# Four stages of a twelve-stage decoder: a bank for the norm, a bank for the peaks, and a new order of steps in the expert retrieval

## The chip, the cores and the metric

The kernel runs on one core of a Trainium2 chip. The metric is the device time of one execution in microseconds (us). It is the median over several runs. The profile is of one further execution.

## The reference

A decoder of four layers, each with a self-attention, a cross-attention and a feed-forward part, all on `x` of 16 batches x 128 tokens x 128 features. Each part is added to `x` after a layer norm. The change touches four of the twelve parts.

- L1's self-attention (L1a in the kernel): 16 heads of 64, with a window mask, a mix of the heads, and an output projection.
- L1's and L3's cross-attentions (L1x, L3x): 16 heads of 8, unmasked.
- L3's feed-forward part (L3f), a retrieval of experts:

```python
q = (xn @ w_q.T).reshape(b, n, 2, h, kd).transpose(2, 0, 1, 3, 4)
sim = jnp.einsum('pbnhd,hkpd->pbnhk', q, keys)          # 2 sides, 8 heads, 32 keys
s, i = jax.lax.top_k(sim, 8)
all_scores = (sx[..., :, None] + sy[..., None, :]).reshape(b, n, h, 64)
scores, pk = jax.lax.top_k(all_scores, 8)                # 8 of the 64 sums a head
o = jnp.einsum('bnd,bnhkd->bnhk', inputs, key_in[idx])
o = gelu(o) * softmax(scores)
return jnp.einsum('bnhk,bnhkd->bnd', o, key_out[idx])
```

## The kernel before

Every part is a stage with its own block of instructions. A stage writes a program for each engine out by hand, batch after batch, and the engines meet only at semaphores. So each engine's order is the order of the text, and a wait holds everything behind it on its engine.

**L1a, `mixed_attention`.** A step n is half a batch (8 heads). TensorE's order in a step is: `turn` (transposes the weights of the step two before into T[0] and T[1]), `scores`, `query` for two steps on (into bank G), `gathered`, `project`, `key` for two steps on (into G), and in every second step `norm`, which transposes the normalised block of a batch two on, also in G (L1378). ScalarE empties G each time: `take_projected` (L1445) and `take_norm` (L1453, which writes `zs`). `free` makes TensorE wait until G is empty.

**L1x and L3x, `narrow_attention`.** A turn t works on several batches at once. TensorE: `scores(t,0)`, `project(t+1)`, `turn_peak(t-1)`, `back(t-1)`, `scores(t,1)`, `phase`, `values(t-2)`. VectorE takes the maximum of the scores of each head (`peak`). `turn_peak` (L1721) transposes it into bank B[0], ScalarE casts it to `peakT` (L1891). `back` then makes the transposed scores in four banks B[0..3], one for each group of 32 rows (L1757, two passes a group), and subtracts the peak (L1762, 16 matmuls in 4 waves of 4). Group 0 comes last and waits for `peakT`, since its bank holds the turned peak until the cast is done. Bank Q takes the values' results, which VectorE divides (L1926, L1928).

**L3f, `expert_retrieval`.** A turn t has 8 steps p (PAIR). In it VectorE selects for batch t, while TensorE, ScalarE and VectorE evaluate batch b = t - 2. For each step of the evaluation: `logits` (L3403, into bank pair A), exponential (L3495, `expd`), `grids` (L3413, into bank pair B), VectorE's `gated` (L3566: B over a threshold, times `expd`), and `turn` (L3423, transposes `gated` into W). A and B exist once. `logits(p+1)` waits until the exponential of p is done, `grids(p+1)` until `gated(p)` is done, the exponential of p until `gated(p-2)`. Other TensorE pieces: `project(b-1)` (L3455) at p=0, `levels(t-1)` (L3445) at p=2, `similar(t+1)` (L3432, L3436) at p=4. ScalarE: logarithm (L3500) behind the exponential of p=1, with a table load before and after it; a cast at p=2; the copy of the levels at p=3; the copies of the similarities (L3515, L3519, L3523) at p=5. VectorE: at p=0 `hw` of the last batch (L3543), 16 maxima (L3574), the 64 sums a head (L3576); at p=1 the best 8 of the sums (L3585); at p=2 `gless` (L3589), the replacement of the chosen, the marks (L3597); at p=3 counts; at p=4 `hw` and 16 indices (L3613); at p=5 and p=6 `spots` (L3548). GpSimd: one subtraction for the low third (L3367), 16 products of `spots` a batch (L3377), one subtraction (L3383).

Of the kernel before, what the change touches and what calls it, by code (L numbers as in the profile page):

```python
# [1285 lines left out]
def mixed_attention(nc, layer, x, w, consts, folded, scale):  # L1286
# [7 lines left out]
    with ExitStack() as ctx:  # L1294
# [36 lines left out]
        def _(pe):  # L1331
            def turn(n):
                for k in range(2):
                    u = 2 * n + k
                    pe.wait_ge(weight_ready, u + 1)
                    wait(pe, prT_ready, u - 1)
                    for g in range(4):
                        last = nc.tensor.transpose(T[k][:, part(g)], pr[:, u % RING, g, :], consts["ident"][:, :])
                    last.then_inc(t_full, 1)
# [14 lines left out]
            def free(qs, ks, ns):  # L1354

                wait(pe, q_ready, bounded(qs, END))
                wait(pe, k_ready, bounded(ks, END))
                wait(pe, zs_ready, bounded(ns, NB))

            def query(n):  # L1360
                b, j = divmod(n, J)
                pe.wait_ge(zs_ready, b + 1)
                free(n, n, b + 1)
                for c in range(4):
                    last = nc.tensor.matmul(G[:, part(c)], w["q"][:, part(4 * j + c)], zs[:, b % KEPT, :], start=True, stop=True)
                last.then_inc(q_full, 1)

            def key(n):
                b, j = divmod(n, J)
                free(n + 1, n, b + 1)  # L1370
# [31 lines left out]
            for n in steps:  # L1402
                b, j = divmod(n, J)
                if inside(n - 2):
                    turn(n - 2)
                if inside(n):
                    scores(n)
                if inside(n + J):
                    query(n + J)
                if inside(n - 2):  # L1410
                    gathered(n - 2)
                if inside(n - 4):
                    project(n - 4)
                if inside(n + J):
                    key(n + J)
                if j == J - 1 and seq(b + 2):
                    norm(b + 2, n + J)

        @block.scalar
        def _(act):  # L1420
# [27 lines left out]
            def take_norm(b):  # L1448
                act.wait_ge(norm_full, b + 1)
                wait(act, q_full, (b - KEPT + 1) * J)  # L1450
                wait(act, k_full, (b - KEPT + 1) * J)
                wait(act, half_done, J * (b - KEPT + 1))
                nc.scalar.copy(zs[:, b % KEPT, :], G[:, 0:P]).then_inc(zs_ready, 1)  # L1453

            for n in steps:
# [11 lines left out]
                if inside(n):  # L1467
                    softened(n, 0)
                if inside(n + J):
                    take_projected(n + J, k_full, kT, k_ready)  # L1470
                if j == J - 1 and seq(b + 2):
                    take_norm(b + 2)
# [117 lines left out]
def narrow_attention(nc, layer, srcT, kvT, x, w, consts, scale, causal=False, rms=None, keyed=None, skip=0):  # L1590
# [5 lines left out]
    folded = "bo" in w  # L1596
    with ExitStack() as ctx:
# [27 lines left out]
        Q, G = m.ps("Q"), m.ps("G")  # L1625
        names = ("consts_ready shift_full shift_ready zeroed eps_ready mv_ready rstd_ready normal_ready phase_full "
# [75 lines left out]
        def _(pe):  # L1702
# [15 lines left out]
            def turn_peak(b):  # L1718
                pe.wait_ge(split_ready, 2 * b + 2)
                wait(pe, exp_ready, b * SIDE)  # L1720
                nc.tensor.transpose(B[:, 0, part(0)], peak[:, b % 2, :, :].rearrange("p r c -> p (r c)"),  # L1721
                                    consts["ident"][:, :]).then_inc(peak_full, 1)
# [15 lines left out]
            def back(b):  # L1738
                order = list(range(1, SIDE)) + [0]
# [45 lines left out]
            def values(b):  # L1785
# [3 lines left out]
                if b == 0 and folded:  # L1789
                    pe.wait_ge(shift_ready, 1)  # L1790
                for j in range(SIDE):
# [34 lines left out]
        def _(act):  # L1826
# [57 lines left out]
            for t in turns:  # L1884
                if not rms and has(t + 1):
                    projected(t + 1)
                if has(t - 1):
# [3 lines left out]
                    nc.scalar.copy(peakT[:, b % 2, :], B[:, 0, part(0)]).then_inc(peak_ready, 1)  # L1891
# [1401 lines left out]
def expert_retrieval(nc, layer, zT, xnT, x, w, consts, homes, heads=8, nk=32):  # L3293
# [9 lines left out]
    with ExitStack() as ctx:  # L3303
# [31 lines left out]
                 "high_ready rest_ready middle_ready low_ready value_ready spotted gless_ready gexp_ready total_ready logz_ready offset_ready own").split()  # L3335
        (preset, sims_full, turned_full, sims_ready, turned_ready, hidden_full, gelu_ready, logit_full, exp_ready,
         level_full, level_ready, grid_full, gated_ready, w_full, hw_ready, y_full, added, spots_y_ready, spots_x_ready,
         high_ready, rest_ready, middle_ready, low_ready, value_ready, spotted, gless_ready, gexp_ready, total_ready, logz_ready, offset_ready,
# [20 lines left out]
        turns = range(-1, NB + 4)  # L3359

        @block.gpsimd
# [25 lines left out]
        def _(pe):  # L3387
# [72 lines left out]
            for t in turns:  # L3460
                b = t - 2
                for p in range(PAIR):
# [66 lines left out]
        def _(dve):  # L3529
# [28 lines left out]
            sides = best[:, :, :].rearrange("p (h s) k -> p h s k", s=2)  # L3558
            for t in turns:
                b = t - 2  # L3560
                for p in range(PAIR):
# [6 lines left out]
                    if p == 0:  # L3568
                        if has(b - 1):
                            weigh(b - 1, 1)  # L3570
                        if has(t):
                            dve.wait_ge(sims_ready, t + 1)
                            for g in range(G):
                                last = v.max(best[:, g, :], sims[:, t % 2, g, :])  # L3574
                            link(last)
                            link(v.tensor_tensor(sums[:, :, :, :],  # L3576
                                                 sides[:, :, 0, :].unsqueeze(3).to_broadcast([P, heads, K, K]),
                                                 sides[:, :, 1, :].unsqueeze(2).to_broadcast([P, heads, K, K]), ALU.add))
                    if p == 1:
# [3 lines left out]
                        if has(t):  # L3583
                            for h in range(heads):
                                last = v.max(gbest[:, t % 2, h, :], sums[:, h, :, :].rearrange("p a b -> p (a b)"))  # L3585
                            link(last)
                    if p == 2:
                        if has(t):
                            v.tensor_tensor(gless[:, :, :], gbest[:, t % 2, :, :],  # L3589
                                            gbest[:, t % 2, :, 0:1].to_broadcast([P, heads, K]),  # L3590
                                            ALU.subtract).then_inc(gless_ready, 1)
                            for h in range(heads):
# [3 lines left out]
                            link(last)  # L3596
                            link(v.tensor_scalar(chosen[:, :, :, :], chosen[:, :, :, :], 3e38, None, ALU.is_ge))  # L3597
                        if has(t - 1):
                            dve.wait_ge(logz_ready, t)
                            wait(dve, exp_ready, 16 * (t - 2))  # L3600
                            v.scalar_tensor_tensor(offset[:, (t - 1) % 2, :], gbest[:, (t - 1) % 2, :, 0], -1.0,
                                                   logz[:, :], ALU.mult, ALU.subtract).then_inc(offset_ready, 1)
                    if p == 3 and has(t):
                        link(v.tensor_reduce(counts[:, :, :], chosen[:, :, :, :], AX.X, ALU.add))
                        wait(dve, spotted, G * t)
                        v.tensor_copy(value[:, :, :].rearrange("p (h s) k -> p h s k", s=2)[:, :, 0, :], counts[:, :, :]
                                      ).then_inc(value_ready, 1)
                    if p == 4:
                        if has(b):
                            weigh(b, 0)  # L3610
                        if has(t):
                            for g in range(G):
                                last = v.max_index(index[:, g, :], best[:, g, :], sims[:, t % 2, g, :])  # L3613
                            link(last)
                    if p == 5 and has(t):
                        link(v.tensor_copy(indexb[:, :, :], index[:, :, :]))
                        wait(dve, level_full, t)
                        find(t, 1, spots_y_ready)
# [353 lines left out]
```

## Time and profile before

| | |
|---|---|
| median of 3 runs | 3126.98 us (3120.69 to 3127.68) |
| the profiled execution: its time | 3130.36 us |
| its span in the profile | 3128.5 us |
| TensorE, weight loads, VectorE, ScalarE, GpSimd busy | 87%, 62%, 66%, 38%, 37% |
| granted TensorE clock, mean | 0.936 |

The span counts from the first to the last instruction of the program. The busy shares are means over twelve stages with different limits, so what a change is worth in one of them has to be read in that stage.

### The profile page before, as it was taken

How to read it: one execution, taken by the hardware profiler on the slowest of the kernel's cores; microseconds unless marked ns; L12 is line 12 of the kernel's file. 1: busy time of each engine (PE TensorE's matmuls, PEld its weight loads, DVE VectorE, ACT ScalarE, POOL GpSimd, SP SyncE). 2: the span in 40 equal slices, each digit the busy share in tenths (PEclk: the TensorE clock that was granted, in tenths of full speed). 3: DMA queues.
4: the chain of work that ended last, by engine and by line, in shares of the span. 5: the costliest groups of instructions: out<-in, count | busy, mean ns of one | idle time of the engine just before them, and what ended most of it. 6: DMA issues, size and time to landing. Idle time of an engine off the chain costs nothing. (4 is left out here: it accounts for less than half of the span.)

```text
span 3128.5 us, 60986 instructions
## 1 busy us (share of the span) xinstructions
PE 2713.6 (87%) x22428; PEld 1940.2 (62%) x22444; DVE 2060.5 (66%) x5008; ACT 1197.2 (38%) x2402; POOL 1156.1 (37%) x1401
## 2 busy tenths in 40 slices
PE   7589597989998979999999798798897597888888
PEld 6467365547776746666787576534797375455555
DVE  3288564237774656565677696398867555599995
ACT  3233132415553432221566365201600133566664
POOL 1186652104443400000455454176502533345552
PEclk9899698989999989999999799799998688899999
DMA  1100000000002033333100100020096000000000
GB/s 62 40 2 2 29 2 2 0 5 1 1 1 85 2 77 99 97 100 95 40 2 2 66 8 4 14 49 0 15 263 159 37 2 2 1 1 1 1 2 14
DMA packets 47906, 108.49 MB, mean 35 GB/s; under 512 B 5632, under 2 KB 10256, under 8 KB 46096
## 3 DMA queue, kind: packets, MB, share of 16 engines
q1 hardware_dynamic: 47632, 104.80, 11.5%
q8 instruction: 176, 2.88, 0.4%
q14 instruction: 98, 0.80, 0.1%
HBM read 99.00 MB, written 5.78 MB: 33 GB/s over the span
## 5 line engine op out<-in xcount | busy, mean ns | idle before, releaser
L3377 POOL TENSOR_TENSOR L3f_spots<-L3f_spots,L3f_value 128x256 bf16<-128x256 bf16 x256 | 168.6, 693 | 169.1 <-DVE L3f_spots L3548 169.1
L3495 ACT ACTIVATE L3f_expd<-L3f_A,L3f_offset 128x512 f32<-128x512 f32 x256 | 162.2, 684 | 91.1 <-PE L3f_A L3403 89.1
L3566 DVE SCALAR_TENSOR_TENSOR L3f_gated<-L3f_B,L3f_expd 128x1024 f32<-128x1024 f32 x128 | 156.5, 1223 | 45.7 <-ACT L3f_expd L3495 38.8
L2435 DVE TENSOR_TENSOR L1f_h<-L1f_gate,L1f_up_ps 128x512 f32<-128x512 f32 x132 | 90.8, 688 | 134.6 <-ACT L1f_gate L2340 115.5
L2308 PEld LDWEIGHTS L1f_y<-weights,L1f_h 128*128 128x128 f32 x1056 | 137.9, 193 | 63.0 <-issue 56.3
L2340 ACT ACTIVATE L1f_gate<-L1f_gate_ps 128x512 f32<-128x512 f32 x132 | 78.9, 598 | 242.0 <-PE L1f_gate_ps L2294 241.8
L3423 PE MATMUL L3f_W<-ident,L3f_gated 128*128 128x128 f32 x1024 | 141.9, 282 | 0.9 <-DVE L3f_gated L3566 0.9
L2308 PE MATMUL L1f_y<-weights,L1f_h 128*128 128x128 f32 x1056 | 138.7, 276 | 4.1 <-DVE L1f_h L2446 4.1
L2294 PE MATMUL L1f_gate_ps<-zT,weights 128*128 128x512 f32 x264 | 137.1, 602 | 0.0
L2296 PE MATMUL L1f_up_ps<-zT,weights 128*128 128x512 f32 x264 | 136.4, 599 | 0.0
L2935 PE MATMUL L2f_values_up<-weights,L2f_values_src 128*128 128x512 f32 x256 | 126.2, 619 | 9.4 <-DVE L2f_values_weighed L2950 9.4
L3026 PE MATMUL L2f_out_y<-weights,L2f_out_h 128*128 128x128 f32 x1024 | 125.4, 285 | 7.1 <-DVE L2f_out_h L3012 6.9
L3423 PEld LDWEIGHTS L3f_W<-ident,L3f_gated 128*128 128x128 f32 x1024 | 111.4, 142 | 31.3 <-issue 30.2
L3026 PEld LDWEIGHTS L2f_out_y<-weights,L2f_out_h 128*128 128x128 f32 x1024 | 122.5, 193 | 10.0 <-DVE L2f_out_h L3012 8.4
L3012 DVE TENSOR_TENSOR L2f_out_h<-weights,L2f_out_share 128x512 f32<-128x512 f32 x128 | 88.4, 692 | 44.7 <-DMA L2f_out_share<-head_shares 36.8
L3403 PE MATMUL L3f_A<-L3f_pickb,L3f_thirds 64*128 64x512 bf16 x768 | 106.6, 384 | 5.1 <-ACT L3f_expd L3495 5.0
L1557 POOL TENSOR_TENSOR L1a_pr<-L1a_pr,L1a_rz 128x512 f32<-128x512 f32 x64 | 66.5, 1040 | 93.8 <-DVE L1a_rz L1520 93.4
L2935 PEld LDWEIGHTS L2f_values_up<-weights,L2f_values_src 128*128 128x128 f32 x256 | 43.8, 190 | 91.1 <-DVE L2f_values_weighed L2950 75.7
L1688 POOL TENSOR_TENSOR L0f_root<-L0f_ms,mhalf 128x32 f32<-128x32 f32 x16 | 86.9, 5433 | 29.7 <-DVE L0f_ms L1952 29.7
L1253 POOL TENSOR_TENSOR L2a_pr<-L2a_pr,L2a_rz 128x512 f32<-128x512 f32 x64 | 65.2, 1039 | 78.6 <-DVE L2a_rz L1213 78.6
L2446 DVE TENSOR_TENSOR L1f_h<-L1f_h,L1f_share 128x512 f32<-128x512 f32 x128 | 87.3, 685 | 10.2 <-DMA L1f_share<-shares 10.2
L1253 POOL TENSOR_TENSOR L2x_pr<-L2x_pr,L2x_rz 128x512 f32<-128x512 f32 x64 | 65.2, 1040 | 71.1 <-DVE L2x_rz L1213 71.1
(667 smaller groups left out, 7265.7 us busy)
## 6 DMA issues: line engine op xcount, KB each, us to landing
L1f_share<-shares SPq DMA_DIRECT2D x128, 256.0 KB, 3.5
L2f_out_share<-head_shares SPq DMA_DIRECT2D x128, 256.0 KB, 7.0
weights<-in_w_L_ffn SPq DMA_DIRECT2D x1, 6432.0 KB, 18.0
weights<-in_w_L_ffn SPq DMA_DIRECT2D x1, 4644.0 KB, 14.4
head_shares<-L2f_values_turnedw SPq DMA_DIRECT2D x16, 256.0 KB, 5.1
weights<-in_w_L_ffn SPq DMA_DIRECT2D x1, 2837.0 KB, 10.4
weights<-in_w_L_attn SPq DMA_DIRECT2D x1, 2180.5 KB, 7.9
weights<-in_w_L_attn SPq DMA_DIRECT2D x1, 2112.0 KB, 8.1
```

What stands on the lines that cost most here:

```text
L1253: nc.gpsimd.tensor_tensor(pr[:, u % RING, :, :], pr[:, u % RING, :, :], rz[:, u % 4, :].unsqueeze(2).to_broadcast([P, 4, P]), ALU.mult).th ...
L2294: nc.tensor.matmul(Gp[n % 2][:, :], w["gate"][:, cols], src, start=True, stop=True).then_inc(gate_full, 1)
L2296: nc.tensor.matmul(Up[n % 2][:, :], w["up"][:, cols], src, start=True, stop=True).then_inc(up_full, 1)
L2308: last = nc.tensor.matmul(Y[g % 2][:, part(j)], h[:, (n - LAG) % RING, part(j)], w["down"][:, part(c)], start=(c == 0 and j == 0), stop=(c ...
L2435: v.tensor_tensor(h[:, n % RING, :], gate[:, n % SRING, :], Up[n % 2][:, :], ALU.mult).then_inc(product_ready, 1)
L2935: nc.tensor.matmul(banks[r % ring][:, 0:cols], src[:, br, :], w[:, h * cols:(h + 1) * cols], start=True, stop=True).then_inc(full, 1)
L3026: last = nc.tensor.matmul(Y[grp % 2][:, part(j)], h[:, n % RING, part(j)], w["down"][:, part(c)], start=(c == 0 and j == 0), stop=(c == CH ...
L3377: nc.gpsimd.tensor_tensor(spots[:, g, :, :], spots[:, g, :, :], value[:, g, :].unsqueeze(1).to_broadcast([P, nk, K]), ALU.mult).then_inc(s ...
L3403: last = nc.tensor.matmul(A[:, i, :], thirds[rows, b % 4, third, p % 4, :], pickb[rows, half(p)], start=(third == 0), stop=(third == 2))
L3423: last = nc.tensor.matmul(W[p // 4][:, part(c)], gated[:, p % 2, i, part(c)], consts["ident"][:, :], start=(p % 4 == 0 and i == 0 and c == ...
L3495: nc.scalar.activation(expd[:, p % 2, i, :], A[:, i, :], ACT.Exp, bias=offset[:, b % 2, h:h + 1]).then_inc(exp_ready, 1)
L3566: v.scalar_tensor_tensor(gated[:, p % 2, :, :], B[:, :, :], K + 0.5, expd[:, p % 2, :, :], ALU.is_gt, ALU.mult).then_inc(gated_ready, 1)
```

## The change

- L1a: `norm` writes T[0] instead of G. It comes before `key`, waits for the copies out of T[0], and the next `turn` into T[0] waits for `zs_ready`. ScalarE copies `zs` before the keys.
- L1x, L3x (neither causal nor keyed): the peak is turned into a free quarter of bank Q. It waits until the batch before is divided. `back` makes all four groups' scores and only then waits for `peakT`.
- L3f: GpSimd makes the 64 sums a head and the marks of the chosen. VectorE's order is new: p=0 maxima; p=1 `hw` of the last batch, indices, their cast; p=2 best of the sums, `gless`, offset; p=3 addition to x, replacement; p=4 `spots` of y; p=5 `hw`, counts, value; p=6 `spots` of x. TensorE's step is `logits(p+1)`, `turn(p-1)`, `grids(p+1)`; `project` moves to p=2, ahead of `levels`.

```diff
@@ mixed_attention: TensorE
+                    if k == 0:
+                        wait(pe, zs_ready, bounded((n + 2) // J + 2, NB))
...
             def norm(b, n):
-                free(n + 1, n + 1, b)
+                wait(pe, prT_ready, 2 * (n - 2) + 1)
                 pe.wait_ge(normal_ready, b + 1)
-                nc.tensor.transpose(G[:, 0:P], normal[:, b % KEPT, :], consts["ident"][:, :]).then_inc(norm_full, 1)
+                nc.tensor.transpose(T[0][:, 0:P], normal[:, b % KEPT, :], consts["ident"][:, :]).then_inc(norm_full, 1)
...
+                if j == J - 1 and seq(b + 2):
+                    norm(b + 2, n)
                 if inside(n + J):
                     key(n + J)
-                if j == J - 1 and seq(b + 2):
-                    norm(b + 2, n + J)
@@ narrow_attention
+    beside = causal or keyed is not None
...
+        turned_peak = B[:, 0, 0:P] if beside else Q[:, 2 * P:3 * P]
...
+                if beside:
+                    wait(pe, exp_ready, b * SIDE)
+                else:
+                    wait(pe, on_ready, b - 1)
...
                 for r in order:
-                    if r == 0:
-                        pe.wait_ge(peak_ready, b + 1)
                     nc.tensor.matmul(B[:, r, :], kT[rows(r), b % 3, :],
...
+                pe.wait_ge(peak_ready, b + 1)
@@ expert_retrieval: GpSimd
+                    pool.wait_ge(best_ready, b + 1)
+                    nc.gpsimd.tensor_tensor(sums[:, :, :, :],
+                                            sides[:, :, 0, :].unsqueeze(3).to_broadcast([P, heads, K, K]),
+                                            sides[:, :, 1, :].unsqueeze(2).to_broadcast([P, heads, K, K]),
+                                            ALU.add).then_inc(sums_ready, 1)
                     pool.wait_ge(middle_ready, b + 1)
...
+                    pool.wait_ge(replaced, b + 1)
+                    nc.gpsimd.tensor_scalar(chosen[:, :, :, :], chosen[:, :, :, :], 3e38, None, ALU.is_ge
+                                            ).then_inc(marked, 1)
@@ expert_retrieval: TensorE
                         logits(*nxt)
+                    gone = (b, p - 1) if p else (b - 1, PAIR - 1)
+                    if has(gone[0]):
+                        turn(*gone)
+                    if has(nxt[0]):
                         grids(*nxt)
-                    if has(b):
-                        turn(b, p)
-                    if p == 0 and has(b - 1):
+                    if p == 2 and has(b - 1):
                         project(b - 1)
```

## Rows read from the trace of the kernel before

**Rows 1.** Order of time, L1a, end of an odd step: start, duration, engine, line, [idle before].
```profile
806.24 1.06 PE L1372 MATMUL L1a_G<-L1a_zs,weights 128*128 128x128 f32 x8
...
807.33 0.59 ACT L1445 COPY L1a_kT<-L1a_G 128x512 f32<-128x512 f32 x1 [2.04 <-PE L1a_G L1372]
...
808.02 0.30 PE L1378 MATMUL L1a_G<-ident,L1a_normal 128*128 128x128 f32 x1 [0.72 <-issue]
808.15 1.05 PE L1338 MATMUL L1a_T<-ident,L1a_pr 128*128 128x128 f32 x8
```
**Rows 2.** Order of time, L1x, one turn, TensorE, ScalarE and VectorE.
```profile
1032.09 0.96 DVE L1926 RECIPROCAL L1x_rz<-L1x_Q 128x128 f32<-128x128 f32 x1 [0.51 <-PE L1x_Q L1797]
...
1034.01 1.69 PE L1757 MATMUL L1x_B<-L1x_qT,L1x_kT 32*128 32x512 f32 x7
...
1034.67 0.29 ACT L1891 CAST L1x_peakT<-L1x_B 128x128 fp32r<-128x128 f32 x1
...
1035.55 0.59 PE L1757 MATMUL L1x_B<-L1x_qT,L1x_kT 32*128 32x512 f32 x1
...
1036.46 1.16 PE L1714 MATMUL L1x_S<-L1x_kT,L1x_qT 64*128 64x128 f32 x16
```
**Rows 3.** Windows: L3f's stretch; stretch, length, busy PE, PEld, DVE, ACT, POOL, clock.
```profile
2700.00:3128.50 428.50, 374.48 (x2975) 235.56 (x2974) 362.02 (x1382) 256.90 (x403) 191.60 (x269) 0.99 0.01 4
```
**Rows 4.** Order of time, VectorE, one turn of L3f and the next turn's start.
```profile
2871.10 1.23 DVE L3566 SCALAR_TENSOR_TENSOR L3f_gated<-L3f_B,L3f_expd 128x1024 f32<-128x1024 f32 x1 [1.16 <-ACT L3f_expd L3495]
...
2872.84 1.58 DVE L3574 MAX8 L3f_best<-L3f_sims 128x8 f32<-128x32 f32 x16
...
2885.84 0.68 DVE L3543 TENSOR_TENSOR L3f_hw<-weights,L3f_W 128x512 f32<-128x512 f32 x1
...
2889.14 1.22 DVE L3566 SCALAR_TENSOR_TENSOR L3f_gated<-L3f_B,L3f_expd 128x1024 f32<-128x1024 f32 x1
...
2896.53 1.22 DVE L3566 SCALAR_TENSOR_TENSOR L3f_gated<-L3f_B,L3f_expd 128x1024 f32<-128x1024 f32 x1 [1.17 <-ACT L3f_expd L3495]
```
**Rows 5.** Order of time, TensorE, the same turn.
```profile
2873.63 1.95 PE L3455 MATMUL L3f_X<-weights,L3f_hw 128*128 128x128 f32 x16
...
2880.45 2.09 PE L3445 MATMUL L3f_Y<-identb,L3f_spots 128*128 128x128 bf16 x32
...
2887.23 1.02 PE L3432 MATMUL L3f_X<-folded_keys,ctxT 128*128 128x512 f32 x2
2888.09 1.05 PE L3436 MATMUL L3f_Y<-ctxT,folded_keys 128*128 128x128 f32 x8
...
2892.96 0.39 PE L3413 MATMUL L3f_B<-L3f_pickb,L3f_levelT 64*128 64x512 bf16 x2 [0.37 <-DVE L3f_gated L3566]
2893.28 1.09 PE L3423 MATMUL L3f_W<-ident,L3f_gated 128*128 128x128 f32 x8
2894.31 0.82 PE L3403 MATMUL L3f_A<-L3f_pickb,L3f_thirds 64*128 64x512 bf16 x6
```
**Rows 6.** Order of time, ScalarE, the same turn.
```profile
2872.30 1.27 ACT L3495 ACTIVATE L3f_expd<-L3f_A,L3f_offset 128x512 f32<-128x512 f32 x2 [1.28 <-PE L3f_A L3403]
...
2876.40 1.27 ACT L3495 ACTIVATE L3f_expd<-L3f_A,L3f_offset 128x512 f32<-128x512 f32 x2
...
2889.19 0.59 ACT L3519 COPY L3f_simsT<-L3f_Y 128x512 f32<-128x512 f32 x1 [0.30 <-PE L3f_Y L3436]
...
2890.33 1.27 ACT L3495 ACTIVATE L3f_expd<-L3f_A,L3f_offset 128x512 f32<-128x512 f32 x2
```
**Rows 7.** Tiles gless and rest: line, tiles, count: min/median/max ns, first and last start.
```profile
L3589 DVE TENSOR_TENSOR L3f_gless<-L3f_gbest x16: 224/1045/1053, 2679.0 to 3057.4; 128x64 f32<-128x64 f32 x16
...
L3367 POOL TENSOR_TENSOR L3f_thirds<-L3f_rest,L3f_thirds x16: 1151/1156/1165, 2684.4 to 3057.2; 128x512 bf16<-128x512 f32 x16
```
**Rows 8.** Order of time, TensorE after two idle times, and one window (clock third last).
```profile
1108.51 0.46 PE L1772 MATMUL L1x_G<-weights,L1x_onT 128*128 128x128 f32 x2 [1.45 <-DVE L1x_onT L1928]
...
3068.80 0.61 PE L3413 MATMUL L3f_B<-L3f_pickb,L3f_levelT 64*128 64x512 bf16 x2 [2.27 <-DVE L3f_gated L3566]
...
3068.40:3071.80 3.40, 3.00 (x14) 1.95 (x16) 3.37 (x5) 0.00 (x0) 1.59 (x3) 0.50 0.00 0
```

More of the change, by code:

```diff
@@ L1452, in take_norm @@
                 wait(act, half_done, J * (b - KEPT + 1))
[L1453 removed]
+                nc.scalar.copy(zs[:, b % KEPT, :], T[0][:, 0:P]).then_inc(zs_ready, 1)
             for n in steps:
@@ L1719, in turn_peak @@
                 pe.wait_ge(split_ready, 2 * b + 2)
-                wait(pe, exp_ready, b * SIDE)
-                nc.tensor.transpose(B[:, 0, part(0)], peak[:, b % 2, :, :].rearrange("p r c -> p (r c)"),
+                if beside:
+                    wait(pe, exp_ready, b * SIDE)
+                else:
+                    wait(pe, on_ready, b - 1)
+                    if b == 0 and folded:
+                        pe.wait_ge(shift_ready, 1)
+                nc.tensor.transpose(turned_peak, peak[:, b % 2, :, :].rearrange("p r c -> p (r c)"),
                                     consts["ident"][:, :]).then_inc(peak_full, 1)
@@ L1738, in back @@
             def back(b):
-                order = list(range(1, SIDE)) + [0]
+                order = list(range(1, SIDE)) + [0] if beside else range(SIDE)
+                if not beside:
+                    wait(pe, exp_ready, b * SIDE)
                 if causal:
@@ L1788, in values @@
                 wait(pe, on_ready, b)
-                if b == 0 and folded:
+                if beside and b == 0 and folded:
                     pe.wait_ge(shift_ready, 1)
+                if not beside:
+                    wait(pe, peak_ready, min(b + 2, NB))
                 for j in range(SIDE):
@@ L1890, in _ @@
                     wait(act, st_full, b - 1)
-                    nc.scalar.copy(peakT[:, b % 2, :], B[:, 0, part(0)]).then_inc(peak_ready, 1)
+                    nc.scalar.copy(peakT[:, b % 2, :], turned_peak).then_inc(peak_ready, 1)
                     exponential(b)
@@ L3359, in expert_retrieval @@
         turns = range(-1, NB + 4)
+        sides = best[:, :, :].rearrange("p (h s) k -> p h s k", s=2)
         @block.gpsimd
@@ L3567, in _ @@
                                                ALU.is_gt, ALU.mult).then_inc(gated_ready, 1)
-                    if p == 0:
+                    if p == 0 and has(t):
+                        dve.wait_ge(sims_ready, t + 1)
+                        wait(dve, sums_ready, t)
+                        for g in range(G):
+                            last = v.max(best[:, g, :], sims[:, t % 2, g, :])
+                        last.then_inc(best_ready, 1)
+                    if p == 1:
                         if has(b - 1):
@@ L3571, in _ @@
                         if has(t):
-                            dve.wait_ge(sims_ready, t + 1)
+                            dve.wait_ge(best_ready, t + 1)
                             for g in range(G):
-                                last = v.max(best[:, g, :], sims[:, t % 2, g, :])
+                                last = v.max_index(index[:, g, :], best[:, g, :], sims[:, t % 2, g, :])
                             link(last)
[L3576 to L3579, printed above, removed]
+                            link(v.tensor_copy(indexb[:, :, :], index[:, :, :]))
+                    if p == 2:
+                        if has(t):
+                            dve.wait_ge(sums_ready, t + 1)
+                            for h in range(heads):
+                                last = v.max(gbest[:, t % 2, h, :], sums[:, h, :, :].rearrange("p a b -> p (a b)"))
+                            link(last)
+                            v.tensor_tensor(gless[:, :, :], gbest[:, t % 2, :, :],
+                                            gbest[:, t % 2, :, 0:1].to_broadcast([P, heads, K]),
+                                            ALU.subtract).then_inc(gless_ready, 1)
+                        if has(t - 1):
+                            dve.wait_ge(logz_ready, t)
+                            wait(dve, exp_ready, 16 * (t - 2))
+                            v.scalar_tensor_tensor(offset[:, (t - 1) % 2, :], gbest[:, (t - 1) % 2, :, 0], -1.0,
+                                                   logz[:, :], ALU.mult, ALU.subtract).then_inc(offset_ready, 1)
+                    if p == 3:
                         if has(b - 1):
@@ L3595, in _ @@
                                                        sums[:, h, :, :].rearrange("p a b -> p (a b)"), 3e38)
[L3596 to L3608, printed above, removed]
+                            last.then_inc(replaced, 1)
+                    if p == 4 and has(t):
+                        wait(dve, level_full, t)
+                        find(t, 1, spots_y_ready)
+                    if p == 5:
                         if has(b):
@@ L3611, in _ @@
                         if has(t):
[L3612 to L3618, printed above, removed]
+                            dve.wait_ge(marked, t + 1)
+                            link(v.tensor_reduce(counts[:, :, :], chosen[:, :, :, :], AX.X, ALU.add))
+                            wait(dve, spotted, G * t)
+                            v.tensor_copy(value[:, :, :].rearrange("p (h s) k -> p h s k", s=2)[:, :, 0, :], counts[:, :, :]
+                                          ).then_inc(value_ready, 1)
                     if p == 6 and has(t):
```

24 lines of the change are left out of this document (7 added, 17 removed).

## The prediction, made before the result was known

> **What bounds the kernel now.** I read the page first: four places of twelve stages are touched, so I then took, for each, the stretch in order of time, and asked there which wait ends last. The second attention (L1a) and the two narrow attentions (L1x and L3x) are bound by TensorE: it stands still only where it waits for a copy that ScalarE makes out of the very bank that it wants next [rows 1, 2]. The retrieval (L3f) is different. VectorE is busy for 362 of 428 us [rows 3], and over the steady turns nearly without a gap: one turn of eight steps takes 2896.53 - 2871.10 = 25.43 us [rows 4]. Beside it run TensorE [rows 5] and ScalarE [rows 6], each with long pieces that fall where VectorE has a long piece too. So in L3f the order of the pieces counts as much as their sum.
>
> The change has four parts; each is costed against the profiled execution's own time, 3130.36 us, which is 3.4 us above the median 3126.98. I take the differences from that execution and put them on the median.
>
> **L1a, the normalised block through T[0].** Before, TensorE makes the keys into G (end 807.30), ScalarE copies G, and only then the norm's transpose, which also wants G, starts at 808.02, after 0.72 us idle; the next step's transposes follow at 808.15 [rows 1]. The idle repeats 13 times between 725 and 924 us, once a batch. After, the transpose goes ahead of the keys into T[0], whose copies are long done, and what follows it never uses G. It costs its 0.13 us in either place, and ScalarE's copy of it lies in the time in which ScalarE waited for the keys. So a batch saves at least 0.72 us, and some more, since back-to-back matmuls start about 0.06 to 0.1 before the modelled end (the turning of 1.09 us is followed after 1.03 [rows 5]). I take 0.8 x 14 (the norms made inside the loop's full part and its ramp) = **11.2 us**. Lower bound (0.72 - 0.13) x 13 = 7.7, if VectorE, which waits for an exponential behind the key copy, keeps the 0.13 by which that copy now comes later; upper 0.9 x 14 = 12.6. Behind the new wait (for zs_ready) the next step's transposes are queued, and all of TensorE behind them. The transpose, 0.30, starts at 806.24 and ScalarE's copy of 128 columns can end near 806.9, while the keys keep TensorE until 807.4: no cost. Without that cover it would be about 0.3 us a batch.
>
> **L1x and L3x, the peak through Q.** Row group 0 of the four waits for peakT, because its bank also holds the turned peak. The first matmuls start at 1034.01; group 0's first pass can start only behind ScalarE's cast, 1034.67 + 0.29 and a handover of 0.05, so at 1035.01 (it is the last of the seven in that row, which end at 1035.70), its second pass starts at 1035.55, and the scores only at 1036.46 [rows 2]. The other three groups had started 1.00 us earlier. A pass takes 0.54 (1035.55 - 1035.01). After, all four groups start at 1034.01, their two passes end at 1034.01 + 2 x 0.54 = 1035.09, and peakT is there (1034.96). The four waves of subtraction behind them then take what group 0 needed for them, 1036.46 - (1035.55 + 0.54) = 0.37 to 0.6, so the scores start near 1035.7 instead of 1036.46: **0.77 us** a turn. Bounds: 0.54 (one pass saved) and 1.0 (the whole lateness).
> The price is the bank Q: the turned peak now waits until VectorE has divided the batch before. In a full turn VectorE's reciprocal starts at 1032.09 and takes 0.96 [rows 2], the multiplication behind it about 0.3, and the matmuls behind the transposition start at 1034.01: 0.4 us to spare, which stays, since both hang on TensorE's own order. In the last two turns there are no projections, and in the last no scores, in between: I put 0.3 us for t=15 and a stall of 1.3 us for t=16, so that this turn ends about 1.2 us later, not earlier. Per stage: 13 x 0.77 + 0.5 - 1.2 = 9.3, for two stages **18.6 us**. From the bounds: 12 to 25.
>
> **L3f, the retrieval.** VectorE loses the sums and the marks, which go to GpSimd. GpSimd's price for 512 elements of float32 is 1.16 us [rows 7]; it is busy for 192 of 428 us [rows 3], so a turn leaves it 14 us and 2.3 us more fit, and both results are wanted a step or more later (sums at p=0, read at p=2; marks at p=3, read at p=5). But that alone shortens nothing if TensorE and ScalarE then set the turn, so I lay out the new turn. A step of TensorE is now logits(p+1), turning(p-1), grids(p+1). From rows 5: logits 0.77 to the next start (0.82 to the end), turning 1.03, grids 0.32, together 2.12; project 1.95 less the overlap, 1.89; levels 2.03; similar 1.85. Handovers 0.05 to 0.1. Zero is the start of logits(1).
> - exp(1) runs 0.87 to 2.14. Behind it ScalarE has the logarithm with two table loads: its next exponential starts 2876.40 - 2872.30 = 4.10 after the last [rows 6], at 4.97, and ends 6.24. Logits(3) wait for it: 6.29. TensorE's other work ends at 4.5, so **it idles 1.7 us**. Before, project (1.89) stood exactly here, at p=0; the change moves it to p=2.
> - VectorE: gated(0) at 0.1, the 16 maxima 1.58, gated(1) at 2.9, then 1.14, hw and the 16 indices 3.30 (2885.84 to 2889.14 [rows 4]), and the cast, about 0.25: gated(2) at 7.6, ends 8.8. Grids(3) wait for it, another 0.7 us of TensorE.
> - grids(3), project and levels in one piece: 8.85 + 0.32 + 1.89 + 2.03 gives logits(4) at 13.1. VectorE has only 3.1 us beside it and idles 2.
> - logits(5) at 15.3, logits(6) at 15.3 + 2.12 + 1.85 = 19.3.
> - similar ends 19.33; ScalarE's copy and cast take 2890.33 - 2889.19 = 1.14, then the exponential 1.27 [rows 6]: logits(7) at 21.85. Two steps at the loop logits, exponential, logits of 0.87 + 1.27 + 0.05 = 2.19: the next logits(1) at **26.2**.
> So a turn gets 0.8 us longer, not shorter. VectorE's work in it is 25.43 less its idle 1.2 [rows 4] less two instructions priced like hw, 2 x 0.68, 22.9 in all; TensorE's is 8 x 2.12 + 5.77 = 22.7; the other 3.5 us are waits for the logarithm, for the indices and for the copies. For turns 1 to 12: +9.6. Turn 0, under the clock's ramp, +0.4; its start, 0.8 earlier (the steps of t=1 that follow the logarithm shrink). Turn 13, without similar and without the clock's fall at 3068.40 [rows 8], -2.6. Turn 14: 0. Turn 15, no selection in it and the grids no longer behind a stall: -1.4. Sum **+5.2 us**. Bounds: with work alone as the limit, 22.9 a turn, it is (22.9 - 25.43) x 13 = -33; if the waits are missed by half a microsecond a turn, -2 to +12. I take the laid-out turn, since its waits are in the code's order and their lengths in the rows.
>
> A rule that speaks against the change: VectorE's small subtraction gless, which reads SBUF alone, takes 224 ns at best but 1045 in the middle [rows 7], its length being then near that of the GpSimd instruction beside it. GpSimd's two new instructions could hold VectorE up in the same way. On the stretch that decides, gated(0) to gated(2), gated and hw keep 1.22 and 0.68 also where GpSimd works [rows 4], and the cast of the indices comes after the sums, which end by 5.3; so I charge nothing. Charged in full once a turn it is 1.16 x 16 = 19 us. The Trainium skill, SBUF — State Buffer, section "SBUF: two separate sides", says that the port pair shared by VectorE and GpSimd is an exclusive lock held for a whole instruction, and that a VectorE operation with two SBUF inputs blocks on it; by that rule, with which the trace agrees, the 19 us would be due only where such an operation stands on the path.
>
> Sum: -11.2 - 18.6 + 5.2 = -24.6, so 3130.4 becomes 3105.8, and on the median 3126.98 - 24.6 = **3102 us**.
>
> **Rivals.**
> *Clock.* TensorE idled 2.27 us at 3068.80 and the granted clock was at 0.50 (1.2 GHz of 2.4) from 3068.40 to 3071.80; an idle of 1.45 us at 1108.51 had no fall behind it [rows 8]. The new idle of 1.7 lies between. A fall of 3.4 us costs 1.7 us of work on the engine that sets the turn: for 7 to 14 turns 12 to 24 us, so 3114 to 3126. Chance 0.18.
> *Slower.* The same falls twice as long, 3.4 us each in 14 turns, +48 us: 3150. It decides from 1.8 us a turn beyond the 26.2. For it: project and levels, the longest piece, follow the stall directly. Against: at 3071.80 the clock was back at once. Chance 0.05.
> *GpSimd holds VectorE up,* once a turn in full: 3102 + 19 = 3121. Against: VectorE has 2 and 1.5 us of slack in the other steps. Chance 0.04.
> *The retrieval gains.* If one of my waits is not there (the logarithm's stall above all), the turn falls to 24.3, -1.1 x 13 - 5 = -19: 3078. Against: exp(2) stands behind the logarithm in the same order. Chance 0.13.
> *The attentions gain nothing,* as their waits pass to VectorE: in L1x VectorE stands only 0.51 us before the reciprocal [rows 2]. Then 3126.98 + 5 = 3132, or with L1a's gain alone 3121. Against: that gap keeps its size, since it hangs on TensorE's own order. Chance 0.04.
> My forecast has 0.56.
>
> **The numbers.** Likeliest 3102, its own range 3094 to 3110. The range for 8 in 10 reaches into the gaining retrieval, to 3084, and over the milder clock case, to 3119. A measurement tells 0.3% (9.4 us) from no change: faster means below 3117.6. Forecast, gain and half of the clock case: 0.56 + 0.13 + 0.09 = 0.78. Same: the other half, the hold-up and most of the last, 0.09 + 0.04 + 0.03 = 0.16. Slower: the long falls and the rest of the last, 0.06.
>
> **What would show it.** L1a: no idle before L1378, batches at 15.6 instead of 16.44. L1x, L3x: no wait of L1757 for peakT, turns at 7.25 instead of 8.02. L3f: gated turns at 26.2; exp(2) after the logarithm and logits(3) right behind it; VectorE's own idle some 3.5 us a turn; the granted clock at 1.0 throughout. Turns under 25.4, or falls of the clock, would make it wrong.

## The result: faster by 0.38%, half of what was forecast

| | before | after |
|---|---|---|
| median of 8 runs | 3126.03 us (3117.97 to 3131.16) | 3114.16 us (3109.49 to 3116.80) |
| profiled execution: span, mean clock | 3128.5 us, 0.936 | 3112.3 us, 0.934 |
| second attention (L1a), first to last instruction | 321.8 | 306.6 |
| narrow attentions (L1x, L3x) | 143.3, 147.7 | 133.0, 133.2 |
| retrieval (L3f) | 479.8 | 499.9 |

The ratio is 0.9962, 95% interval 0.9952 to 0.9972: 11.9 us less, where 24.6 were forecast. By stage, in the two profiled executions: -15.2, -10.3, -14.5 and +20.1 us, together -19.9 beside the spans' -16.2; the untouched stages took 3.7 more. They differ by as much between other profiles: the untouched stretch from L1x to L3x takes 1375.4 to 1382.7 us in the eleven of them.

**L1a, after.** Order of time at the end of an odd step, to be laid beside [rows 1]: start, duration, engine, line, [idle before].
```profile
784.86 0.27 PE L1379 MATMUL L1a_T<-ident,L1a_normal 128*128 128x128 f32 x1
...
784.97 1.06 PE L1373 MATMUL L1a_G<-L1a_zs,weights 128*128 128x128 f32 x8
...
785.86 1.04 PE L1340 MATMUL L1a_T<-ident,L1a_pr 128*128 128x128 f32 x8
```
None of the three has an idle time in brackets. From the first of them to the turn's start 1.00 us passes, before 1.91 (806.24 to 808.15). A batch takes 15.51 us instead of 16.44.

**L1x, after.** The same view of one turn, beside [rows 2].
```profile
1021.26 0.96 DVE L1937 RECIPROCAL L1x_rz<-L1x_Q 128x128 f32<-128x128 f32 x1 [0.51 <-PE L1x_Q L1808]
...
1023.19 1.14 PE L1765 MATMUL L1x_B<-L1x_qT,L1x_kT 32*128 32x512 f32 x8
...
1023.85 0.29 ACT L1902 CAST L1x_peakT<-L1x_Q 128x128 fp32r<-128x128 f32 x1
...
1024.19 0.67 PE L1771 MATMUL L1x_B<-L1x_peakT,L1x_minus 32*128 32x128 f32 x16
...
1024.79 1.16 PE L1717 MATMUL L1x_S<-L1x_kT,L1x_qT 64*128 64x128 f32 x16
```
All eight passes stand in one row, and the scores start 1.60 us behind the first of them (2.45 before). A turn takes 7.17 us instead of 8.01. The price shows in the last turn, where nothing lies between the values and the turned peak:
```profile
1079.40 0.30 PE L1729 MATMUL L1x_Q<-ident,L1x_peak 128*128 128x128 f32 x1 [1.50 <-DVE L1x_onT L1939]
```

**L3f, after.** TensorE in one turn, beside [rows 5].
```profile
2732.38 0.82 PE L3423 MATMUL L3f_A<-L3f_pickb,L3f_thirds 64*128 64x512 bf16 x6
...
2734.65 0.82 PE L3423 MATMUL L3f_A<-L3f_pickb,L3f_thirds 64*128 64x512 bf16 x6
2735.41 1.09 PE L3443 MATMUL L3f_W<-ident,L3f_gated 128*128 128x128 f32 x8
2736.43 0.39 PE L3433 MATMUL L3f_B<-L3f_pickb,L3f_levelT 64*128 64x512 bf16 x2
2738.75 0.82 PE L3423 MATMUL L3f_A<-L3f_pickb,L3f_thirds 64*128 64x512 bf16 x6 [1.93 <-ACT L3f_expd L3517]
2739.51 1.09 PE L3443 MATMUL L3f_W<-ident,L3f_gated 128*128 128x128 f32 x8
2741.75 0.39 PE L3433 MATMUL L3f_B<-L3f_pickb,L3f_levelT 64*128 64x512 bf16 x2 [1.15 <-DVE L3f_gated L3587]
2742.07 2.05 PE L3475 MATMUL L3f_X<-weights,L3f_hw 128*128 128x128 f32 x16
2743.96 2.10 PE L3465 MATMUL L3f_Y<-identb,L3f_spots 128*128 128x128 bf16 x32
2745.99 0.82 PE L3423 MATMUL L3f_A<-L3f_pickb,L3f_thirds 64*128 64x512 bf16 x6
...
2754.97 0.82 PE L3423 MATMUL L3f_A<-L3f_pickb,L3f_thirds 64*128 64x512 bf16 x6 [0.48 <-ACT L3f_expd L3517]
...
2759.51 0.82 PE L3423 MATMUL L3f_A<-L3f_pickb,L3f_thirds 64*128 64x512 bf16 x6
```
The turn is 2759.51 - 2732.38 = 27.13 us, where 25.43 stood before [rows 4] and 26.2 was laid out. The two waits that the prediction named are there: 1.93 us for the exponential behind the logarithm, then 1.15 us for `gated`. Behind them project and levels stand as one block of 4 us, with nothing left of TensorE's work to fill the wait in front of it.

ScalarE, VectorE and GpSimd in the same turn, around those waits, beside [rows 4, 6]:
```profile
2733.24 1.26 ACT L3517 ACTIVATE L3f_expd<-L3f_A,L3f_offset 128x512 f32<-128x512 f32 x2 [1.01 <-PE L3f_A L3423]
2734.53 1.28 ACT L3522 ACT_TABLE_LOAD   x1
...
2737.34 1.26 ACT L3517 ACTIVATE L3f_expd<-L3f_A,L3f_offset 128x512 f32<-128x512 f32 x2
```
```profile
2739.38 1.05 DVE L3603 CAST L3f_indexb<-L3f_index 128x128 bf16<-128x128 uint32 x1
2740.47 1.23 DVE L3587 SCALAR_TENSOR_TENSOR L3f_gated<-L3f_B,L3f_expd 128x1024 f32<-128x1024 f32 x1
```
```profile
2735.92 1.07 POOL L3379 TENSOR_TENSOR L3f_sums<-L3f_best 128x512 f32<-128x512 f32 x1
2739.19 1.16 POOL L3384 TENSOR_TENSOR L3f_thirds<-L3f_rest,L3f_thirds 128x512 bf16<-128x512 f32 x1 [2.21 <-ACT L3f_thirds L3526]
2746.09 1.50 POOL L3387 TENSOR_SCALAR L3f_chosen<-L3f_chosen 128x512 f32<-128x512 f32 x1 [5.74 <-DVE L3f_chosen L3624]
```
`gated` waits for VectorE's cast of the indices, and that takes 1.05 us. The cast starts 0.19 after GpSimd's subtraction for the low third and ends 0.08 after its end. Before, `gless` met this subtraction and took 1045 ns in the middle [rows 7]; now it takes 224. So the loss has not grown, it has moved to an instruction for which `gated` and then TensorE wait. The sums (2735.92 to 2736.99) are long over by then; the marks come 5 us later.

**The clock.** In turns 1 to 14 of L3f the granted clock fell to 0.50 (1.2 GHz of 2.4) seven times, at 2765.8, 2793.1, 2875.1, 2902.4, 2957.0, 3038.9 and 3066.2, before only at 3068.4 [rows 8]. (Both kernels also have it at 0.50 around the stage's start, up to turn 0, and at the very end.) Window of the first; columns as in [rows 3].
```profile
2765.80:2769.20 3.40, 3.32 (x16) 1.94 (x16) 3.33 (x15) 1.71 (x3) 1.15 (x1) 0.50 0.00 0
```
TensorE in the same turn, with the logits behind the idle time at 1.47 us instead of 0.82, but no idle left ahead of the grids at 2769.17:
```profile
2765.88 1.47 PE L3423 MATMUL L3f_A<-L3f_pickb,L3f_thirds 64*128 64x512 bf16 x6 [1.93 <-ACT L3f_expd L3517]
2767.27 1.97 PE L3443 MATMUL L3f_W<-ident,L3f_gated 128*128 128x128 f32 x8
2769.17 0.40 PE L3433 MATMUL L3f_B<-L3f_pickb,L3f_levelT 64*128 64x512 bf16 x2
```
The slow stretch swallows the 1.15 us that TensorE would have waited for `gated`. So such a turn takes 27.46 us instead of 27.16 (means of the five among turns 1 to 12 with a fall, and of the seven without): a fall costs 0.3 us here.

### The profile page after: what moved, and what is told of

Same layout as the page of the kernel before. It is cut to its first block and busy times, and to the rows that moved or that the text cites. A ratio compares the mean times of both kernels' runs of the same rounds, so it can differ in the third digit from the quotient of the medians.

```text
span 3112.3 us, 60956 instructions
## 1 busy us (share of the span) xinstructions
PE 2699.9 (87%) x22444; PEld 1936.3 (62%) x22444; DVE 2040.9 (66%) x4976; ACT 1195.4 (38%) x2402; POOL 1179.2 (38%) x1433
## 5 line engine op out<-in xcount | busy, mean ns | idle before, releaser
L3397 POOL TENSOR_TENSOR L3f_spots<-L3f_spots,L3f_value 128x256 bf16<-128x256 bf16 x256 | 149.6, 621 | 69.1 <-DVE L3f_spots L3570 69.1
```

Source lines behind the costliest of these rows:

```text
L3397: nc.gpsimd.tensor_tensor(spots[:, g, :, :], spots[:, g, :, :], value[:, g, :].unsqueeze(1).to_broadcast([P, nk, K]), ALU.mult).then_inc(s ...
```

## The experiments

Each kernel was timed against the kernel before on the same chip. "Turn" is the time from one turn's first `gated` to the next one's in L3f.

**1. The attentions without the retrieval's change.** All edits of L3f taken back, those of L1a, L1x and L3x kept. The core of it, against the changed kernel:
```diff
-                    pool.wait_ge(best_ready, b + 1)
-                    nc.gpsimd.tensor_tensor(sums[:, :, :, :],
...
-                    if p == 2 and has(b - 1):
...
+                    if p == 0 and has(b - 1):
```

> The changes of L1a, L1x and L3x alone, L3f as before. If the spans of the stages in the two profiles tell the shares (L1a -14.8, L1x -10.3, L3x -14.5 us, L3f +20.1), this runs in 3126 - 36 = 3090 us, between 3086 and 3096. If the attentions gave less than the profiles show and L3f cost less too, it is near 3105. L3f's turn must be 25.4 us as before.

Measured: 3092.61 us (3088.84 to 3095.91), ratio 0.9892 (0.9875 to 0.9909), so -32.9 us; turns 25.42. The attentions' terms, -29.8, were if anything too small. The loss is all in L3f.

**2. The retrieval's change alone.** The reverse, against the changed kernel:
```diff
-                nc.tensor.transpose(T[0][:, 0:P], normal[:, b % KEPT, :], consts["ident"][:, :]).then_inc(norm_full, 1)
+                nc.tensor.transpose(G[:, 0:P], normal[:, b % KEPT, :], consts["ident"][:, :]).then_inc(norm_full, 1)
...
-                    nc.scalar.copy(peakT[:, b % 2, :], turned_peak).then_inc(peak_ready, 1)
+                    nc.scalar.copy(peakT[:, b % 2, :], B[:, 0, part(0)]).then_inc(peak_ready, 1)
...
```

> The change of L3f alone. By the profiles: 3126 + 20 = 3146 us (3140 to 3150), turns of 27.1 to 27.5 us. If L3f's loss is smaller than the one profile shows: 3131 to 3138.

Measured: 3145.16 us (3141.42 to 3151.12), ratio 1.0065 (1.0050 to 1.0079), so +19.7 us; turns 27.11 to 27.44. -32.9 + 19.7 = -13.2, against -11.9 measured for the whole: the two halves add up.

**3. Project one step earlier.**
```diff
-                    if p == 2 and has(b - 1):
+                    if p == 1 and has(b - 1):
                         project(b - 1)
```

> The changed kernel with project at p=1 instead of p=2. Theory A (project was taken out of TensorE's wait for the exponential behind the logarithm): its 1.9 us fit into that idle time, the turn falls from 27.2 to about 25.3 and the kernel to 3114 - 25 = 3089 us. Theory B (the turning ahead of the grids lengthens every step, and it does not matter where project stands): 3112 to 3116.

Measured: 3079.86 us (3078.45 to 3085.31), ratio 0.9861 (0.9844 to 0.9878), so -45.6 us, 33.7 below the changed kernel where theory A had 25. TensorE, the same stretch of the turn:
```profile
2726.79 0.82 PE L3423 MATMUL L3f_A<-L3f_pickb,L3f_thirds 64*128 64x512 bf16 x6
...
2728.96 2.05 PE L3475 MATMUL L3f_X<-weights,L3f_hw 128*128 128x128 f32 x16
2730.94 0.82 PE L3423 MATMUL L3f_A<-L3f_pickb,L3f_thirds 64*128 64x512 bf16 x6
2731.70 1.09 PE L3443 MATMUL L3f_W<-ident,L3f_gated 128*128 128x128 f32 x8
2733.88 0.39 PE L3433 MATMUL L3f_B<-L3f_pickb,L3f_levelT 64*128 64x512 bf16 x2 [1.09 <-DVE L3f_gated L3587]
```
Project (2.05) now lies exactly where TensorE stood for 1.93 us. The step behind it, from `gated(3)` to `gated(4)`, falls from 5.25 to 3.40 and the turn from 27.13 to 25.27. No fall of the clock is left in turns 1 to 14 (one window over the whole stretch shows 0.99):
```profile
2674.50:3077.50 403.00, 366.21 (x2906) 230.75 (x2902) 337.37 (x1299) 242.09 (x381) 203.79 (x293) 0.99 0.01 4
```
The twelve turns 1 to 12 bring 24.0 us, as theory A had it. Turn 13 brings 2.2 and turn 14, at 21.63 us instead of 25.09, 3.5, which it had left out. In the two profiled executions L3f is 29.6 us shorter; the remaining 6 lie in stages that the edit does not touch.

**4. The cast of the indices behind the replacement.** VectorE's cast moves from the end of p=1, ahead of `gated`, to p=3.
```diff
@@ p == 1, behind the 16 indices
-                            link(v.tensor_copy(indexb[:, :, :], index[:, :, :]))
@@ p == 3, behind the replacement
+                            link(v.tensor_copy(indexb[:, :, :], index[:, :, :]))
```

> The changed kernel with VectorE's cast of the indices behind the replacement at p=3 instead of at p=1, so that it no longer meets GpSimd's subtraction for the low third. Theory A (the cast is blocked there for 0.8 us and delays gated(2), grids(3) and project): the turn gets 0.8 us shorter, 3114 - 11 = 3103 us. Theory B (TensorE waits for something else there): 3112 to 3116.

Measured: 3110.78 us (3108.01 to 3111.45), ratio 0.9952 (0.9939 to 0.9966), so -14.7 us, only 2.8 below the changed kernel. The time is that of theory B, but the cast did get shorter, as theory A says. The cast's tile, engine, op, count: min/median/max ns, in the changed kernel and in this one:
```profile
L3603 DVE CAST L3f_indexb<-L3f_index x16: 226/1046/1056, 2643.4 to 3039.6; 128x128 bf16<-128x128 uint32 x16
```
```profile
L3627 DVE CAST L3f_indexb<-L3f_index x16: 214/218/227, 2640.0 to 3042.0; 128x128 bf16<-128x128 uint32 x16
```
The step from `gated(1)` to `gated(2)` falls from 5.50 to 4.42 us, and the turn to 26.03, but only in two turns. In the other ten of turns 1 to 12 the clock falls and the turn is 27.4 to 27.5:
```profile
2733.74 0.82 PE L3423 MATMUL L3f_A<-L3f_pickb,L3f_thirds 64*128 64x512 bf16 x6 [1.93 <-ACT L3f_expd L3517]
2734.50 1.97 PE L3443 MATMUL L3f_W<-ident,L3f_gated 128*128 128x128 f32 x8
2736.40 0.61 PE L3433 MATMUL L3f_B<-L3f_pickb,L3f_levelT 64*128 64x512 bf16 x2
2736.93 2.52 PE L3475 MATMUL L3f_X<-weights,L3f_hw 128*128 128x128 f32 x16
```
With `gated` no longer late there is no wait for the slow stretch to lie in: turnings, grids and half of project are paid in full, 1.45 us a fall instead of 0.3.

**5. Both edits, 3 and 4.**
```diff
-                    if p == 2 and has(b - 1):
+                    if p == 1 and has(b - 1):
...
-                            link(v.tensor_copy(indexb[:, :, :], index[:, :, :]))
...
+                            link(v.tensor_copy(indexb[:, :, :], index[:, :, :]))
```

> The changed kernel with project at p=1 and the cast of the indices at p=3. If TensorE's long idle time is what made the clock fall in the run with the late cast alone, none falls here, and the two gains add up: turns of 25.28 - 1.08 = 24.2 us, 3080 - 14 = 3066 us. If the late cast makes the clock fall in its own right: turns of 25.6 and more, 3080 to 3085.

Measured: 3068.00 us (3065.70 to 3073.05), ratio 0.9816 (0.9799 to 0.9834), so -57.3 us; turns 24.19 to 24.27, no fall in turns 1 to 14. The cast's 1.08 us a turn comes through once the wait behind the logarithm is filled. This version is 45 us below the changed kernel and 24 below experiment 1, which has L3f as before.

**6. The changed kernel with TensorE's old step** (logits, grids, turning of the same step).
```diff
-                    gone = (b, p - 1) if p else (b - 1, PAIR - 1)
-                    if has(gone[0]):
-                        turn(*gone)
-                    if has(nxt[0]):
                         grids(*nxt)
+                    if has(b):
+                        turn(b, p)
```

> The changed kernel with TensorE's old step: logits(p+1), grids(p+1), turning(p). Theory A (the new step is a gain by itself, since the grids no longer wait for gated with the turning behind them): the short steps go from 2.27 back to 2.4, 0.5 to 1 us a turn more, 3114 + 10 = 3124 us. Theory B (the turning ahead of the grids is what made the retrieval slower): turns of 26 us or less, 3100 us.

Measured: 3131.86 us (3128.56 to 3139.91), ratio 1.0021 (1.0011 to 1.0031), so +6.6 us, 18.5 above the changed kernel. The direction is theory A's, the size almost double. Of turns 1 to 12 those without a fall of the clock take 27.7 us (one 28.1), the five with one 29.1 to 30.5. So the new step is a gain by itself: 0.6 us a turn, and cheaper falls. Theory A had the short steps of 2.27 grow to 2.4, and they did not: from `gated(3)` to `gated(4)` it takes 6.07 us instead of 5.25, and two further steps take 0.3 more each. From `gated(1)` to `gated(2)` it takes 4.68 instead of 5.50, because the cast and GpSimd's subtraction come in the other order here, so the 0.6 is what is left behind that gain. Two views of one stretch, VectorE and GpSimd:
```profile
2739.21 0.23 DVE L3601 CAST L3f_indexb<-L3f_index 128x128 bf16<-128x128 uint32 x1
```
```profile
2739.23 1.22 POOL L3384 TENSOR_TENSOR L3f_thirds<-L3f_rest,L3f_thirds 128x512 bf16<-128x512 f32 x1 [2.74 <-ACT L3f_thirds L3524]
```
Here the cast starts 0.02 us ahead of the subtraction and takes 0.23; in the changed kernel it starts 0.19 behind it and takes 1.05.

**7. The attentions, and of L3f only GpSimd's sums and marks,** with VectorE's and TensorE's old orders. Against experiment 1 (VectorE):
```diff
-                            link(v.tensor_tensor(sums[:, :, :, :],
...
+                            last.then_inc(best_ready, 1)
...
+                            dve.wait_ge(sums_ready, t + 1)
...
-                            link(v.tensor_scalar(chosen[:, :, :, :], chosen[:, :, :, :], 3e38, None, ALU.is_ge))
+                            last.then_inc(replaced, 1)
...
+                        dve.wait_ge(marked, t + 1)
```

> The attentions' change, and in L3f only the sums and the marks moved to GpSimd, with VectorE's and TensorE's order as before. If VectorE's load were the limit: 1.4 us a turn less, 3092.6 - 18 = 3075 us. Against it: in the old order GpSimd is busy with the spots until 5.9 us into the turn and with the subtraction for rest until 7.1, so the sums would come at 8.2, while VectorE wants them at 5.7: it waits 2.5 us, and the turn gets about 1.1 us longer, 3107 us. I hold to the second.

Measured: 3136.54 us (3131.23 to 3141.97), ratio 1.0033 (1.0023 to 1.0043): 44 us above experiment 1. GpSimd and VectorE around the sums:
```profile
2793.76 10.17 POOL L3397 TENSOR_TENSOR L3f_spots<-L3f_spots,L3f_value 128x256 bf16<-128x256 bf16 x16 [9.41 <-DVE L3f_spots L3568]
2803.90 1.16 POOL L3403 TENSOR_TENSOR L3f_rest<-L3f_simsT,L3f_thirds 128x512 f32<-128x512 f32 x1
2805.02 1.06 POOL L3379 TENSOR_TENSOR L3f_sums<-L3f_best 128x512 f32<-128x512 f32 x1
```
```profile
2806.11 1.11 DVE L3603 MAX8 L3f_gbest<-L3f_sums 128x8 f32<-128x64 f32 x8 [2.85 <-POOL L3f_sums L3379]
```
In the old order the sums stand on GpSimd behind 16 products and a subtraction, and VectorE waits 2.85 us for them, about as expected. The total did not come out as expected. A turn without a fall of the clock takes 27.4 us instead of 25.4. In it, `gated(0)` to `gated(1)` and `gated(2)` to `gated(3)` are 1.1 and 1.4 us shorter, since VectorE has lost the sums and the marks. But `gated(1)` to `gated(2)` is 3.1 longer, with the wait for the sums, and `gated(3)` to `gated(4)` 1.5 longer, with a wait for the marks (0.41) that was not foreseen; what makes up the rest of that 1.5 was not tried. Seven falls add some 1.5 us each, and the first turn, with a further fall of 6.8 us in it, takes 32.7 instead of 26.6: 2.0 x 12 + 10 + 6 = 40 of the 44. In the old order the new work on GpSimd is a loss. VectorE's new order asks for it later and has no such wait in the full turns; what the new order would give without GpSimd's work, no run shows.

**8. L1a's change alone,** against the kernel before:
```diff
-                nc.tensor.transpose(G[:, 0:P], normal[:, b % KEPT, :], consts["ident"][:, :]).then_inc(norm_full, 1)
+                nc.tensor.transpose(T[0][:, 0:P], normal[:, b % KEPT, :], consts["ident"][:, :]).then_inc(norm_full, 1)
...
```

> The change of L1a alone. By the stage's spans in the profiles 3126 - 14.8 = 3111 us; by the batches alone (16.44 to 15.51, 13 of them) 3126 - 12 = 3114 us.

Measured: 3112.85 us (3106.97 to 3117.74), ratio 0.9956 (0.9940 to 0.9973), so -12.5 us, between the two times expected.

**9. The change of L1x and L3x alone,** against the kernel before:
```diff
+        turned_peak = B[:, 0, 0:P] if beside else Q[:, 2 * P:3 * P]
...
-                    nc.scalar.copy(peakT[:, b % 2, :], B[:, 0, part(0)]).then_inc(peak_ready, 1)
+                    nc.scalar.copy(peakT[:, b % 2, :], turned_peak).then_inc(peak_ready, 1)
...
```

> The change of L1x and L3x alone. If the parts add up (attentions -33, L1a -12.5): 3126 - 20.5 = 3105 us. By the two stages' spans in the profiles of before and of the change, -10.3 and -14.5, it would be 3101; the second holds 4 us of a slower start of L3x in the profile of before (first interval 9.3 us instead of 7.1), and I hold to 3105. If the peak in bank Q makes L1x and L3x wait in each turn, it is above 3110.

Measured: 3108.09 us (3100.81 to 3109.99), ratio 0.9937 (0.9923 to 0.9951), so -19.2 us, near the 20.5 expected. With experiment 8 this makes -31.7, against -32.9 for both at once.

## Why the prediction was right, and where it failed

**L1a: right.** Forecast 0.8 a batch and -11.2; measured 0.93 a batch (16.44 to 15.51), -15.2 between the two executions, and -12.5 with this part alone. The wait for `zs_ready` cost nothing, as forecast.

**L1x and L3x: right.** Forecast 0.77 a turn, measured 0.84. The last turn: 1.2 us longer forecast, 6.66 instead of 5.52 measured. Forecast -18.6 together, -19.2 with this part alone. The -14.5 of L3x between the two executions is more than L1x's -10.3 because L3x started slowly in the one of before: 18.23 us to its first turned peak where L1x took 16.07, and 9.33 to the next where L1x took 7.09, with a fall of the clock at 2518.88. Those 4 us are no gain of the change: in experiment 2, which has the old L3x too, the stage took 143.2, as L1x did.

**L3f: the step that failed.** The term was +5.2 and came out at +20.1 between the two executions (+19.7 with this part alone), outside the term's own bounds, -33 to +12. The direction was right, and so was the main mechanism: a turn grows since project was taken out of TensorE's wait behind the logarithm, and experiment 3, which puts it back, takes 1.86 us off each turn. What failed is the sum for the turn, 26.2: it priced the cast of the indices at 0.25 and the handovers at 0.05, and so was too short by 0.93 us. It also put the clock at full speed throughout. What surrounds the full turns was off both ways. Position of each piece after logits(1), from the laid-out turn and from the rows after:

| | laid out | measured |
|---|---|---|
| logits(3), behind the logarithm | 6.29 | 6.37 |
| grids(3), behind `gated(2)` | 8.85 | 9.37 |
| logits(4), behind levels | 13.1 | 13.61 |
| logits(7), behind the copies | 21.85 | 22.59 |
| next logits(1) | 26.2 | 27.13 |

- *The cast of the indices,* priced 0.25, took 1.05. The prediction reasoned that it comes after the sums, and it does; it left out GpSimd's subtraction for the low third, which was there before and now falls on it. Its rival of GpSimd holding VectorE up named only the two new instructions of GpSimd and had a chance of 0.04. The cast accounts for the half microsecond between logits(3) and grids(3), the rest of the 0.8 being made up by pieces of VectorE laid out too long. Experiment 4, which moves the cast, takes 1.08 off that step. The Trainium skill, SBUF — State Buffer, section "SBUF: two separate sides", says of the port pair of VectorE and GpSimd that whichever instruction starts first has it for its whole length; the trace agrees, with 0.23 us ahead of the subtraction and 1.05 behind it. The section names VectorE operations with two SBUF inputs or in a two-port mode; the prediction went by the first of the two alone. The cast has one input, and no run here shows its mode.
- *The loop logits, exponential, logits* was laid out at 2.19 and TensorE's step at 2.12. In the rows the exponential of p=1 starts at 2733.24 and the logarithm's table load behind it at 2734.53, while the next logits start at 2734.65: a handover of 0.15, not 0.05, and steps of 2.27, as they stood in the kernel before too (turn 14). Over the three plain steps behind levels this makes the 0.23 from logits(4) to logits(7), and 0.19 more to the next turn. This is read from the trace; no run isolates it.
- *Turns 1 to 12* give +21.8 where 9.6 were forecast: 0.93 x 12 = 11.2 and 0.3 x 5 for the falls of the clock, less some 0.5 as the turns before were 25.46 in the mean. *Turn 0* gave -2.4 (forecast +0.4), the start +0.1 (-0.8), turn 13 -0.3 (-2.6), which has a fall again where the forecast had none, turn 14 +1.8 (0), which has a fall and a step of 7.01 us, and turn 15 -0.9 (-1.4). The sum is +20.1.
- *The clock.* The forecast said 1.0 throughout; it fell in 7 turns. The rival with a fall in 7 to 14 turns came true in number, and not in price: 1.7 us a fall was assumed, 0.3 was paid, as the slow stretch lay in the wait for `gated`. Where that wait is gone, the price was 1.45 (experiment 4). That the idle behind the logarithm brings the falls of this kernel is shown by experiments 3 and 5, which fill it and have none in turns 1 to 14. Why the clock falls in some turns and not in others with the same idle is open.

**The sum.** -24.6 was forecast. The attentions brought 3 us more and the retrieval 15 us less, which gives -12.6, with -11.9 measured. The time lies inside the range for 8 in 10 (3084 to 3119), but outside the forecast's own, 3094 to 3110. It is also where the clock rival begins (3114), and that is luck: the falls it speaks of brought at most 4 us (0.3 x 5, and what turns 13 and 14 lost), and the longer turn did the rest.

## What to carry to other kernels

When the order of an engine's pieces changes, lay the new turn out for every engine, with the pieces that the change does not name: a short instruction that costs 0.2 us can cost five times as much when another engine's old piece comes to lie on it. A long wait that is in the code's order (here 2.84 us between two exponentials, for the logarithm and its table loads) wants a piece of independent work of its own length in front of it; moving that piece by one step was worth 34 us, 30 of them in the stage's own span. And a cost that a wait conceals comes back when the wait is removed, so the two edits have to be tried together.

## What the runs showed of the hardware

- With TensorE idle for 1.93 us once a turn, and for 1.15 us more 1.85 us later, the granted clock fell to 0.50 in 7 of turns 1 to 14. With the second idle time gone it fell in 11 (experiment 4), with the first filled and 1.10 left in none (experiment 3). Idle times of 1.32 and 1.14 in one turn had falls too, in 7 of the 14 (experiment 6). In six of the seven turns here the fall began 0.03 to 0.20 us before the end of the 1.93. An idle of 2.27 us in turn 13 had a fall before [rows 8]; the same idle in experiments 1, 8 and 9 had none. Idle time alone does not tell in which turn the clock falls.
- A VectorE cast of one input, 128x128 from uint32 to bf16, takes 0.22 us alone, 1.05 when it starts 0.19 behind a GpSimd subtraction, and 0.23 when it starts 0.02 ahead of one. The small subtraction `gless`, 1045 ns in the middle before [rows 7], takes 224 after, where nothing of GpSimd lies beside it.
- GpSimd's comparison of 128x512 float32 against a constant takes 1.49 us, its addition of two such operands 1.07 and its subtraction 1.16.
